# A macaron block with routed experts: GpSimd clears 320 unused columns behind most of its indirect transfers

### What is the reference?

```
def reference(x, WQ, WK, WV, WO, gate_w, w1, w2, w3):      # x: 16 x 256 x 128, f32
    def ffn(x):                                            # 4096 tokens, 8 experts, top 2
        flat = x.reshape(-1, d)
        probs = softmax(flat @ gate_w.T)
        weights, idx = top_k(probs, 2)                     # normalised to sum 1
        combine = sum(one_hot(idx, 8) * weights)
        h1 = einsum('nd,ehd->neh', flat, w1); h3 = einsum('nd,ehd->neh', flat, w3)
        y = einsum('neh,edh->ned', silu(h1) * h3, w2)
        return einsum('ned,ne->nd', y, combine)
    x = x + 0.5 * ffn(layernorm(x))
    x = x + attention(layernorm(x))                        # causal, 16 heads of 8
    x = x + 0.5 * ffn(layernorm(x))
    return x
```

### What does the change do?

A buffer `apart` of 128 x 320 f32, which nothing reads, and a semaphore `spaced` are added. Behind each scatter of sets 0, 1 and 3, each gather of set 0, and each of the first 40 of the 52 gathers of sets 2 and 3, GpSimd sets that buffer to zero, after it has waited for the preceding such clear. The scatters and gathers inside the attention stage and the last twelve gathers have none. That makes 76 + 24 + 40 = 140 clears.

```diff
+        apart = sb("apart", [P, 320], F32)
...
+        spaced = sem("spaced")
...
+            spaces = [0]
+
+            def space():
+                if spaces[0]:
+                    pool.wait_ge(spaced, spaces[0])
+                ps.memset(apart[:, :], 0.0).then_inc(spaced, 1)
+                spaces[0] += 1
+
             def scatter(s, t, pace=None, ks=range(2)):
...
                         in_=xs[:, R0[s] + t, :], in_offset=None).then_inc(scattered[s], 16)
+                    if s != 2:
+                        space()
...
             for d, (s, t, k) in enumerate(GATHERS[0]):
                 pool.wait_ge(y_ready, done(gather_unit(0, d), D_HID))
                 gather(s, t, [k])
+                space()
...
             for d, (s, t, k) in enumerate(GATHERS[1]):
                 pool.wait_ge(y_ready, done(gather_unit(1, d), D_HID))
                 gather(s, t, [k])
+                if d < len(GATHERS[1]) - 12:
+                    space()
```

### What did one profiled run look like?

The page is one execution under the profiler, slowest core; times in us unless marked ns, Lnnn a source line. Parts: engine busy times, 40 slices in busy tenths (PEclk is TensorE's granted clock), DMA queues, the critical chain, the costliest instruction groups (busy, mean ns, idle before and its releaser), DMA issues.

```text
span 655.0 us, 20954 instructions
## 1 busy us (share of the span) xinstructions
PE 509.3 (78%) x7918; PEld 397.2 (61%) x7918; DVE 444.2 (68%) x1005; ACT 377.8 (58%) x707; POOL 311.5 (48%) x360
## 2 busy tenths in 40 slices
PE   1475868789796759788788997778698789898985
PEld 1343857668684436556565665555367579687873
DVE  6754855446583767788797888776257376477887
ACT  5753745457473326566666774656555457466765
POOL 6774255641555233556555340555605430566662
PEclk9985997969997968999999998999969799898998
DMA  9982823426774401212212544210134356643221
GB/s 274 328 254 73 238 77 90 129 82 142 164 154 96 131 12 35 87 53 66 71 52 83 155 133 139 92 56 31 39 76 124 90 120 123 141 119 87 66 81 53
DMA packets 125951, 72.28 MB, mean 110 GB/s; under 512 B 51872, under 2 KB 118688, under 8 KB 125856
## 3 DMA queue, kind: packets, MB, share of 16 engines
q1 hardware_dynamic: 118944, 56.78, 33.1%
q0 software_dynamic: 6912, 14.17, 7.3%
HBM read 18.88 MB, written 34.87 MB: 82 GB/s over the span
## 4 chain that ended last, share of the span: by engine, by line
PE 41%; DVE 22%; issue 12%; POOL 5%; another core or an unknown queue 4%; ACT 4%; DVEq 2%; SPq 1%; DMA 1%; POOLq 0%; ACTq 0%
DVE negmax L1462 9%; PE bank L1686 6%; PE bank L1684 5%; PE bank L1685 5%; DVE pt L1320 4%; PE bank L1829 4%; PE bank L1940 3%; PE bank L1821 3%; PE bank L1823 3%; DVE X L1337 2%; PE bank L2002 2%; POOL yg L738 2%; PE bank L2005 2%; PE bank L1957 2%
## 5 line engine op out<-in xcount | busy, mean ns | idle before, releaser
L738 POOL DMA_INDIRECT yg<-sorted_y,row x108 | 111.7, 1035 | 149.2 <-PE bank L1979 43.3
L1328 DVE SCALAR_TENSOR_TENSOR pt<-bank,pt 128x512 f32<-128x512 f32 x122 | 84.2, 690 | 123.8 <-PE bank L1686 57.6
L724 POOL DMA_INDIRECT sorted_x<-xs,row x108 | 114.4, 1059 | 95.4 <-ACT pt L945 36.4
L1074 ACT ACTIVATE pt<-bank 128x768 f32<-128x768 f32 x128 | 103.8, 811 | 80.4 <-PE bank L1979 78.1
L1462 DVE TENSOR_REDUCE negmax<-bank 128x6 f32<-128x768 f32 x128 | 121.7, 956 | 42.0 <-PE bank L1957 38.3
L939 ACT ACTIVATE pt<-bank 128x512 f32<-128x512 f32 x122 | 72.9, 598 | 46.5 <-PE bank L1686 26.3
L1320 DVE TENSOR_TENSOR pt<-pt 128x512 f16<-128x512 f32 x122 | 83.4, 683 | 0.1
L1821 PE MATMUL bank<-w2h,pt 128*128 (+1 forms) x488 | 73.3, 226 | 8.2 <-ACT pt L945 5.6
L945 ACT ACTIVATE pt<-pt 128x512 f16<-128x512 f32 x122 | 76.5, 627 | 3.2 <-DVE pt L1328 3.2
L1940 PE MATMUL bank<-zc 63*64 63x128 f16 (+1 forms) x1024 | 48.1, 265 | 37.2 <-DVE negmax L1462 33.0
L1823 PE MATMUL bank<-w2l,pt 128*128 (+1 forms) x488 | 72.9, 226 | 1.4 <-issue 1.4
(11 more groups left out here) (184 smaller groups left out, 1316.3 us busy)
## 6 DMA issues: line engine op xcount, KB each, us to landing
sorted_y<-yb SPq DMA_DIRECT2D x82, 128.0 KB
sorted_x<-zeros SPq DMA_DIRECT2D x2, 2944.0 KB, 13.1
zc<-qk_rows SPq DMA_DIRECT2D x72, 64.0 KB
qk_rows<-qksplit SPq DMA_DIRECT2D x16, 256.0 KB
sorted_x<-zeros SPq DMA_DIRECT2D x1, 2432.0 KB, 13.0
sorted_x<-zeros SPq DMA_DIRECT2D x1, 2176.0 KB, 9.6
X<-x_in SPq DMA_DIRECT2D x8, 256.0 KB, 5.1
zc<-w_up SPq DMA_DIRECT2D x8, 256.0 KB, 5.3
```

Of the source, the lines that this page charges most:

```text
L724: ps.indirect_dma_start(out=sorted_x[s], out_offset=bass.IndirectOffsetOnAxis(ap=row[:, s, k, t:t + 1], axis=0), in_=xs[:, R0[s] + t, :], ...
L738: ps.indirect_dma_start(out=yg[:, a % D_YG, k, :], out_offset=None, in_=sorted_y[s], in_offset=bass.IndirectOffsetOnAxis(ap=row[:, s, k, t ...
L1074: s_.activation(pt[:, hg, (u % 2) * 768:(u % 2 + 1) * 768].rearrange("p (a n) -> p a n", a=2), bank[:, B_ST:B_ST + 2, 0:384], ACT.Exp, sca ...
L1328: v_.scalar_tensor_tensor(prod[:, n % D_H], bank[:, B_H3 + n % 2, :], 1.0 / WSCALE, silu[:, n % D_H], ALU.mult, ALU.mult).then_inc(prod_do ...
```

### What were the times without the change?

| | |
|---|---|
| time, median of 3 (lowest to highest) | 655.99 us (652.28 to 659.22) |
| profiled execution: its time, its span | 656.79 us, 655.0 us |
| TensorE matmul busy | 509.3 us (78%) |
| VectorE busy | 444.2 us (68%) |
| ScalarE busy | 377.8 us (58%) |
| GpSimd busy | 311.5 us (48%) |
| mean granted TensorE clock | 0.923 of full speed |
| chain of waits, share "issue" | 11.7% |
| chain of waits, "another core or an unknown queue" | 4% |
| scatters L724, 108 of them | 114.4 us, 1059 ns each |
| gathers L738, 108 of them | 111.7 us, 1035 ns each |

### Faster or slower?

New time over old: 0.9758, so faster.

The changed kernel took 637.49 us (median of 10, 633.48 to 640.21); the kernel before, run beside it, took 653.22 us (median of 10). The ratio is 0.9758, with a 95% interval of 0.9719 to 0.9798: faster. The profiled execution spans 636.8 us, against 655.0 us: the two profiled executions lie 18.2 us apart, the medians 15.7 us.

A forecast was written before the change was run, and what follows sets the result against it. It took GpSimd's back-to-back transfers to hold up the other engines in the expert layers. Gains of about 8, 5, 7 and 2 to 3 us sum to 22 us, giving 634 us; it predicted 635 us, range 618 to 654 us.

The forecast's parts named there:

- The reading of the profile: In set 1's scatter burst the transfers hold everybody up, not bandwidth or arithmetic; each needs somewhat over 1.26 us of something shared.
- If 1.6 us is above what the shared thing needs, the stops go: In the bursts: clears space transfers about 1.6 us; about 22 us of named stops go, a guessed 15 us in smaller ones.
- The terms of the sum: Whole kernel: about 8 us before set 1, 5 in set 0's gathers, 7 in set 3's scatters, 2 to 3 in the tail.
- 8 us were expected ahead of set 1's loads: First layer's scatters: of some 20 us freed only about 8 count, since set 1's loads wait for the last scatter.
- 5 us were expected from the gathers of set 0: Gathers of set 0: clears there give about 5 us.
- 7 us from set 3's scatters: Scatters of set 3: clears there give about 7 us.
- 2 to 3 us in the tail: Tail: about 2 to 3 us gained, as its 52 gathers then need nearly 80 us themselves.
- 7 to 8 of its 22 us to gathers: Gathers: about 5 us in set 0 and about 2 to 3 us in the tail.
- The strongest way to the other side: Bursts: stops stay whatever the spacing, some 60 unhidden clears add 18 us, giving 674 us; slower by over 1%: 0.10.

### Why was the prediction right in direction and near in size, and where its terms missed?

**The main cause: GpSimd's indirect transfers, issued back to back, hold up the other engines, and the clears put time between them.** Before, ten scatters followed each other every 1.26 us and VectorE stood still for 9.61 us. With clears the distance is 1.51 us, that stop 4.21 us, and the kernel 2.4% faster (637.49 against 653.22 us). It is the time that a clear takes that counts, and not its being there: with clears of one column (distance 1.27 us, same instructions and waits) the kernel took 657.55 us and the stop of 9.61 us was back; with 320 columns on one partition (1.48 us) it took 637.55 us; with 640 columns (1.77 us) 635.18 us. In this last kernel the final twelve gathers have no clears, and there, with eight gathers 1.24 to 1.40 us apart, VectorE stood still for 6.14 us again. Bytes don't make the hold: with scatters of half the bytes and no clears the kernel took 653.41 us, and the stops stayed at 7.5 and 8.1 us. No run put plain idle time in place of a clear, and none changed the number of rows of a transfer.

**The reading of the profile: right as far as it was tested.** The prediction said that neither bandwidth nor arithmetic limits in a stop, because the DMA engines were 17% busy, and that each transfer seems to need somewhat more than 1.26 us of something shared. That half the bytes left the stops as they were, and that a distance of 1.77 us ended them, bears this out. What is shared it didn't say, and the runs don't show it.

**"If 1.6 us is above what the shared thing needs, the stops go": this step failed.** The prediction added a clear of 0.38 us to the time of a transfer and part of the idle time ahead of it, and took 1.6 us; the distance became 1.51 us. The stops did not all go. In the scatters of set 1 the stop shrank from 9.61 to 4.21 us, and units then took 3.2 to 3.3 us each. In the gathers of set 0 it went from 5.60 to 7.18 us, in set 3's scatters from 6.69 to 6.97 us. With clears of 640 columns no such stop stood in these three places: units ran every 1.98 us in set 1's scatters, with 1.77 to 1.98 us between transfers, and in set 3's scatters, mostly 1.77 us apart, VectorE waited at most 1.6 us until its units ran out. So 1.51 us was too little, and 1.77 us was enough in set 3's scatters.

**The terms of the sum.** 8 us were expected ahead of set 1's loads; the stage of the first layer's scatters gave 13.6 us (117.8 to 104.2 us). The term was too small because it let set 1's scatters start at 86.20 us, as before. But stops in set 0's scatters shrank too (6.77, 5.46 and 4.15 us before, 4.29 and 3.04 us after), and set 1's began at 79.76 us. From there the count held: 32 scatters and a layer norm took 55 us, to 134.96 us, where the prediction had 54, and GpSimd waited for others only three times in them. 5 us were expected from the gathers of set 0, and 1.9 came; 7 us from set 3's scatters, and 4.1 came; 2 to 3 us in the tail, and 0.5 came. The last three are differences of single executions, and a stage without clears in any run, the attention, took from 263.9 to 269.7 us; so they say little one by one. The first layer's term stands clear of that: its scatters took 115.5 to 118.3 us in the four traces without long clears behind scatters, and 102.4 to 107.3 us in the four with them.

**Luck in the number.** The stages sum to 18.2 us less, and the medians lie 15.7 us apart, where 22 us were forecast. That 637.49 us still lies near the 635 us forecast has two causes that the prediction did not know of: the term for the first layer was too small while the others were too large, and it subtracted from 656 us, the median of three executions, where ten executions of the kernel before have 653.22 us.

**Scatters and gathers did not give the same.** The prediction gave 7 to 8 of its 22 us to gathers. With clears behind the scatters alone the kernel took 637.46 us, and with clears behind the gathers alone 652.01 us, a ratio of 1.0009 to the kernel before (0.9970 to 1.0047). That is not because gathers don't hold the others up: the stop of 5.60 us in the gathers of set 0 was still 7.18 us at 1.50 us between gathers, and with 640 columns VectorE waited at most 1.03 us in that run of gathers. Whether the gathers' own waits for units and buffers also play a part is not shown.

**The strongest way to the other side did not come, but half of it is there.** The prediction's rival was that the stops depend on the number of transfers and stay whatever the spacing, at 674 us. The clears of 640 columns refute it. That clears make GpSimd late is real: with 640 columns VectorE waited 8.31 us for a layer norm behind scatters, 11.34 us until the first units of set 1 could be loaded behind the last scatter, and 8.50 us in set 3's part. At 320 columns GpSimd issues almost without a pause in set 1's scatters. So the distance is a compromise of two costs, and at 320 and 640 columns the ratios to the kernel before, 0.9758 and 0.9775, can't be told apart.

**The clock** was not in the sum. Over the first layer's scatters its mean was 0.78 to 0.85 of full speed before and 0.94 to 1.00 after; behind the long stop, in which TensorE was busy 1.03 of 3 us, it had been at its lower level of 1.2 GHz (0.50). How much of the 13.6 us is the clock's was not separated.

**What is open:** what the shared thing is. In the stop of 9.61 us TensorE had gaps of 0.3 to 1.5 us that wait for nothing shown ("issue"), and ScalarE stood idle for 6.92 us until 96.39 us with the releaser "remote", so it is nothing of VectorE's alone. Other traffic of the DMA engines is not it: all 226 packets from 91 to 100 us are those of GpSimd's own transfers, and no instructions were loaded in that time. The Trainium skill, SBUF — State Buffer, section "SBUF: two separate sides", has contention between engines only at the port pair that GpSimd and VectorE share, and says that TensorE and ScalarE never wait there. By that rule alone a burst could delay VectorE and what depends on it, but not TensorE between two matmuls that need nobody; the trace shows TensorE with five matmuls in 3 us, and so another cause. The Trainium skill, Perfetto Trace Analysis, section "DMA Instruction — SWDGE (GPSIMD)", says that the profile's interval of such an instruction ends when its descriptors are generated, not when data has moved. The runs agree: it took 1062 ns with half the bytes and 1059 ns with all. That the generating or announcing of 128 rows' descriptors (the orders that the DMA engines work off) is what holds the others up fits both, and was not isolated.

### What carries over to other kernels?

When all engines stop together at low DMA load, look at what GpSimd issues at that time: here a run of indirect transfers 1.26 us apart stopped VectorE and ScalarE and most of TensorE after some four transfers. Spread them, and measure more than one distance: 1.51 us shortened one of three long stops, and clears that made it at least 1.77 us ended all three. Do it only where GpSimd has slack, and put small work that others wait for (a layer norm) ahead of the scatters, not behind; this order was not tried here. Clears of 320 columns behind the gathers gave nothing that could be measured.

### What did the runs show of the hardware that was not expected?

- The hold is a matter of pace: at 1.26 us between transfers VectorE stood still for 9.61 us, at 1.51 to 1.93 us a unit took 3.2 to 3.3 us, and at 1.77 to 1.98 us, behind clears of 640 columns, 1.98 us, as with no transfer beside it.
- It comes back where the clears end: behind clears of 640 columns, eight gathers 1.24 to 1.40 us apart brought a stop of 6.14 us.
- An idle time of 0.30 us stands ahead of a transfer that follows another, and 0.17 us ahead of one that follows a clear, so a clear of 0.38 us costs GpSimd only 0.25 us.
- A clear of 128 x 1 f32 takes 115 ns, of 1 x 320 354 ns, of 128 x 320 380 ns, of 128 x 640 648 ns: its time goes by columns, and hardly by partitions.
